# A vision tower layer on one core: the class token's output product on VectorE, masked queries on ScalarE, and the last group's attention in other PSUM banks

## What was changed

The class token's output product goes from TensorE to VectorE: 16 multiply-adds for each half of the columns (8 parts k, high and low), a few in each step, sum over the parts on each partition into cls_sum; one float32 product with ones sums over the partitions, for the first half in step 10 and for the second in the last step. The two halves are finished and stored apart, with the class token's variance in step 10. c2w and its copies go. The masked queries of groups 3 to 16 are made by ScalarE, as four activations, instead of one GpSimd operation. The attention of the last group goes to the banks Q and HT instead of F, so that it needn't wait for the rows of group 15, and the second half of those rows comes behind it on VectorE. The loop over steps 11 to 14 is written out.

```diff
-        FIRST = 11
-        PASSES = (LAST - 1 - FIRST) // 2
+        FIRST = 15
...
+        O_of = lambda n: (Q if one_of(n, LAST) else F)[:, 0:B * R * GV]
+        OT_of = lambda n: (HT if one_of(n, LAST) else F)[:, 768:1024].rearrange("p (q n) -> p q n", q=2)
...
 ... (gpsimd, step)
-                    if load:
-                        queries(i + 1)
+                    if one_of(i, 10):
+                        cls_scale_second()
...
-                    if attend and not load:
-                        cls_scale_second()
-                    if not attend:
-                        cls_whole()
 ... (scalar)
+                def queries(n):
+                    for r in range(R):
+                        m = a_.activation(QA[:, :, r, :], qkc[:, 0, :, :], ACT.Copy, scale=mask_q[:, r:r + 1])
+                        if r < R - 1:
+                            link(m)
+                    m.then_inc(s["qb_ready"], 1)
...
                     if load:
                         keys(i + 1)
+                        queries(i + 1)
                         values(i + 1)
 ... (tensor)
                 def cls_output(half_):
-                    (16 parts of 128x256 matmuls, twice: Q <- c2w, fh / fl)
+                    pe.wait_ge(s["htok_ready"], 11 if half_ == 0 else LAST)
+                    pe.wait_ge(s["cls_summed"], half_ + 1)
+                    mm(HT[:, 0:512], ones[:, :], cls_sum[:, :], start=True, stop=True).then_inc(s["cls_product"], 1)
...
                         queries_keys_hi(i + 1, 1 - u)
+                        if one_of(i, 10):
+                            cls_output(0)
                         queries_keys_lo(i + 1, 1 - u)
-                    if attend and not load:
-                        run(cls_output(0)).then_inc(s["cls_product"], 1)
                     if attend:
                         attention(i)
+                    if attend and not load:
+                        cls_output(1)
...
 ... (vector)
+                def cls_sums(half_, ns):
...
+                    for n in ns:
+                        part_ = (fh, fl)[n % 2][:, n // 2, at].bitcast(F32)
+                        column = c2[:, n // 2:n // 2 + 1]
+                        if n == 0:
+                            m = v.tensor_scalar(cls_sum[:, :], part_, column, None, ALU.mult)
+                        else:
+                            m = v.scalar_tensor_tensor(cls_sum[:, :], part_, column, cls_sum[:, :], ALU.mult, ALU.add)
...
+                def cls_step(i, place):
+                    if one_of(i, 2, 3, 4, 5, 6, 7, 8, 9) and place in (0, 3):
+                        cls_sums(0, [2 * (i - 2) + place // 3])
+                    if one_of(i, 10):
+                        cls_variance_second(place)
+                    if one_of(i, 11, 12, 13, 14):
+                        cls_sums(1, [4 * (i - 11) + place])
...
                     if attend:
                         scores(i)
                         weights(i)
+                    if attend:
+                        rows(i - 1, 1 - u, (0, 1) if load else (0,))
                     if not attend:
-                        cls_rows()
-                    if attend:
-                        rows(i - 1, 1 - u)
+                        cls_rows(1)
                         last_rows(i - 1, 1 - u)
...
+                    cls_step(i, 1)
                     if load:
                         queries_keys(i + 1)
                     if attend:
                         attention(i)
+                    cls_step(i, 2)
+                    if attend and not load:
+                        rows(i - 1, 1 - u, (1,))
                     if attend:
                         attended(i, u)
                     if ahead:
                         powers_second(i + 2)
+                    if one_of(i, 10):
+                        cls_rows(0)
                     if load:
                         values(i + 1)
                     if attend:
                         variance_second(i, htok[u])
+                    cls_step(i, 3)
```

More of the change, by code:

```diff
@@ L48, in held_by @@
     return before[-1] if before else None
-F1_FIRST, F1_SECOND, V_FIRST, CLS_SPLIT = 2, 16, 14, 8
+F1_FIRST, F1_SECOND, V_FIRST = 2, 16, 14
 C_ID, C_PERM, C_MV, C_MQ, C_MK, C_POW = 0, 128, 256, 260, 264, 268
@@ L182, in tower @@
         QA = sb("QA", [P, B, R, D])
-        with ExitStack() as under_keys:
-            c2w = sb("c2w", [P, K, 2, N], F32R, under_keys)
         KB = sb("KB", [P, B, 2, D])
-        sb("keys_rest", [P, B * 2 * D])
+        cls_sum = sb("cls_sum", [P, 512])
         pm, pt = sb("pm", [P, R, K, C]), sb("pt", [P, R, K, C])
@@ L191, in tower @@
         xr, xi = (xc[:, i, :].rearrange("p (r c) -> p r c", r=R) for i in range(2))
-        cls_y, cls_lo = (t[0:C, :, :, :].rearrange("p r k c -> p (r k c)") for t in (pm, pt))
+        cls_y = cls_sum[0:C, :]
         qt = pt[:, :, :, :].rearrange("p r k c -> p (r k c)")[:, 0:R * P].rearrange("p (r a b) -> p r a b", r=R, a=8)
@@ L204, in tower @@
         c1h, c1l = (sb(n, [P, K], F32R) for n in ("c1h", "c1l"))
-        c2p = sb("c2p", [P, K, 2], F32R)
         c2 = sb("c2", [P, K])
@@ L280, in tower @@
                  c_ready hi2_done lo2_done otok_read var2_ready h2b_ready f0_done f1_done y0_done y_ready
-                 y_out filled cls_var cls_biased cls_split cls_added cls_ready cls_spread cls_product cls_moved cls_rows cls_out f2_done y2_done dve_passed sp_passed pe_passed dve_chain act_chain pool_chain""".split()
+                 y_out filled cls_var cls_biased cls_split cls_added cls_summed cls_product cls_rows cls_out f2_done y2_done dve_passed sp_passed pe_passed dve_chain act_chain pool_chain""".split()
         s = {n: sem(n) for n in names}
@@ L309, in steps @@
                 step(i, i % 2)
[L310 to L317, removed]
+            for i in range(FIRST, LAST + 2):
                 step(i, i % 2)
@@ L373, in store, with store_cls @@
                                      E[C * r:C * r + C, :]).then_inc(s["y_out"], 16)
-                def store_cls():
-                    wait("cls_rows", 4)
-                    sp.dma_start(out[:, 0, :], cls_y).then_inc(s["cls_out"], 16)
+                def store_cls(half_):
+                    wait("cls_rows", half_ + 1)
+                    sp.dma_start(out[:, 0, 512 * half_:512 * half_ + 512], cls_y).then_inc(s["cls_out"], 16)
                 def load_wq(k):
@@ L412, in step @@
                         load_x(i + 2)
-                    if not attend:
-                        store_cls()
+                    if one_of(i, 11):
+                        store_cls(0)
                     if attend and later(i, 2):
                         store(i - 1)
+                    if not attend:
+                        store_cls(1)
                     if not attend:
@@ L423, in _ @@
                 sp.wait_ge(s["y_out"], 64 * (LAST - 1) + 3 * 64)
-                sp.wait_ge(s["cls_out"], 16)
+                sp.wait_ge(s["cls_out"], 2 * 16)
             @block.gpsimd
@@ L573, in scale_second @@
                     g.tensor_tensor(t, t, ffn_bias[:, :], ALU.add).then_inc(s["h2b_ready"], 1)
[L575 to L580, removed]
                 def cls_scale_second():
@@ L717, in attended_hi @@
                         a_.activation(hh[w][:, ks, :], hw[w][:, ks, :], ACT.Copy).then_inc(s["hi2_done"], 1)
[L719 to L729, removed]
                 def seed(n):
@@ L870, in step @@
                     attend, load, ahead = parts(i)
-                    if attend and not load:
-                        cls_columns()
                     if attend:
@@ L884, in step @@
                     if not attend:
-                        cls_low(0)
-                        cls_low(1)
                         store_last(act, (2, 3))
@@ L889, in step @@
                         keys(i + 1)
+                        queries(i + 1)
                         values(i + 1)
-                steps(act, start, step, link, 2 * 4)
+                steps(act, start, step, link, 2 * 7)
             @block.tensor
@@ L1016, in attention @@
                     pe.wait_ge(s["vb_ready"], n + 1)
-                    if later(n, 2):
+                    if one_of(n, LAST):
+                        pe.wait_ge(s["qk_evac"], LAST + 1)
+                    elif later(n, 2):
                         pe.wait_ge(s["y0_done"], n - 1)
+                    of_n = O_of(n).rearrange("p (b r g) -> p b r g", b=B, r=R)
                     for i in range(B * S):
                         b, q = i // S, i % S
-                        m = mm(O[32 * q:32 * q + 32, b, :, :].rearrange("p r g -> p (r g)"),
+                        m = mm(of_n[32 * q:32 * q + 32, b, :, :].rearrange("p r g -> p (r g)"),
                                ET[:, 16 * (q % 2) + 2 * b + q // 2, :], VB[:, B * q + b, :, :].rearrange("p r g -> p (r g)"), start=True, stop=True)
@@ L1028, in attention_turned @@
                     pe.wait_ge(s["ot_ready"], n + 1)
-                    if later(n, 2):
```

(79 more changed lines are left out.)

## The computation

```
h = 2 Re(sum_n C (A-1)/log A * A^t)          # x gives C: 32 images x 64 rows, 64 modes, 1024 elements
h = concat(cls_tok, h)                        # 32 x 65 x 1024; the class token is the same in all images
h = h + attention(layernorm(h))               # per token: 32 x 32 scores between d and e over the heads
h = h + layernorm(h) @ W.T + bias + experts   # the low-rank experts are folded into W
```

## Where the time went without the edit

| | |
|---|---|
| time, median of 3 runs | 512.47 us (511.58 to 514.02) |
| the profiled execution: its time, its span | 512.16 us, 510.4 us |
| busy: TensorE, VectorE, ScalarE, GpSimd | 490.2, 395.6, 204.5, 248.8 us |
| granted TensorE clock, mean | 0.993 |
| a step of a group, between two starts of the scores (428.52, 454.27) | 25.75 us |
| VectorE in the last attention: reciprocal, product, transposition | 0.36, 0.42, 0.66 us |
| VectorE idle in the step at 454 to 472 us: before the scores, the second half of E, the evacuation of qk, the sum into hw | 0.79, 1.00, 2.27, 0.60 us |
| TensorE, float32 product of 256 columns (T<-ot,cst) | 0.43 us |

### Profiler output for the unedited kernel

How to read it: one execution, slowest core, us unless ns; L and a number is a source line. 1 busy time by engine, 2 the same in 40 slices (tenths; PEclk the granted TensorE clock), 3 DMA queues, 4 the chain that set the end, 5 groups by cost and what they waited for, 6 DMA issues and landing times.

```text
span 510.4 us, 12881 instructions
## 1 busy us (share of the span) xinstructions
PE 490.2 (96%) x5373; PEld 445.6 (87%) x5373; DVE 395.6 (78%) x513; ACT 204.5 (40%) x260; POOL 248.8 (49%) x196
## 2 busy tenths in 40 slices
PE   4989899989999999999999999999999999999997
PEld 2435577889999999999999999999999999999997
DVE  6998983798878787778787867777787877776784
ACT  5355723624151645151515452424242525252520
POOL 0137971416766637386758273716261626250324
PEclk9979999999999999999999999999999999999999
DMA  8983001011212130303030212131212120202111
GB/s 342 406 334 103 12 3 34 22 42 44 54 30 66 28 69 22 73 13 74 21 84 14 63 32 63 33 64 33 63 32 64 32 61 31 57 26 56 29 44 51
DMA packets 50538, 34.75 MB, mean 68 GB/s; under 512 B 36120, under 2 KB 44696, under 8 KB 49976
## 3 DMA queue, kind: packets, MB, share of 16 engines
q1 hardware_dynamic: 50200, 33.77, 23.2%
q10 hardware_dynamic: 288, 0.26, 0.2%
HBM read 21.30 MB, written 12.73 MB: 67 GB/s over the span
## 4 chain that ended last, share of the span: by engine, by line
PE 84%; DVE 7%; DMA 4%; issue 2%; ACT 2%; POOL 1%; SPq 0%; DVEq 0%; ACTq 0%
PE F L911 32%; PE Q L911 25%; PE T L929 6%; PE T L972 3%; PE HT L938 3%; PE F L1075 3%; DMA qk_scratch<-qk 2%; PE Q L1044 2%; PE HT L1075 1%; PE F L1021 1%; PE T L1034 1%; PE F L1032 1%; DMA qkc<-qk_scratch 1%; PE T L1075 1%; DMA lora_a<-in_fa 1%
## 5 line engine op out<-in xcount | busy, mean ns | idle before, releaser
L911 PE MATMUL F<-fh,hh 128*128 128x256 f32 x504 | 104.2, 288 | 0.0
L911 PE MATMUL F<-fl,hh 128*128 128x256 f32 x504 | 101.1, 281 | 0.0
L911 PE MATMUL Q<-wh,hh 128*128 128x256 f32 x384 | 89.2, 297 | 0.0
L560 POOL TENSOR_TENSOR QA<-qkc,cst 128x1024 f32<-128x1024 f32 x16 | 34.0, 2123 | 112.9 <-DMA qkc<-qk_scratch 87.4
L911 PE MATMUL Q<-wl,hh 128*128 128x256 f32 x384 | 83.1, 282 | 0.0
L911 PEld LDWEIGHTS F<-fh,hh 128*128 128x128 f32 x504 | 77.3, 188 | 2.5
L911 PEld LDWEIGHTS F<-fl,hh 128*128 128x128 f32 x504 | 77.6, 188 | 0.0
L911 PE MATMUL F<-fh,hl 128*128 128x256 f32 x504 | 67.7, 287 | 0.0
L717 ACT ACTIVATE hh<-hw 128x512 fp32r<-128x512 f32 x32 | 20.2, 633 | 116.1 <-DVE hw L1390 114.6
L911 PEld LDWEIGHTS Q<-wh,hh 128*128 128x128 f32 x384 | 63.4, 189 | 1.1
L911 PEld LDWEIGHTS Q<-wl,hh 128*128 128x128 f32 x384 | 63.4, 188 | 0.4
(11 more groups left out here) (248 smaller groups left out, 873.3 us busy)
## 6 DMA issues: line engine op xcount, KB each, us to landing
out_rows<-E SPq DMA_DIRECT2D x60, 128.0 KB, 2.1
stage<-in_wt SPq DMA_DIRECT2D x4, 1024.0 KB, 11.7
ring<-in_wq SPq DMA_DIRECT2D x8, 512.0 KB, 12.2
qk_scratch<-qk SPq DMA_DIRECT2D x16, 256.0 KB
qkc<-qk_scratch SPq DMA_DIRECT2D x32, 128.0 KB, 2.7
wsum<-in_wkv SPq DMA_DIRECT2D x1, 2048.0 KB, 19.6
xc<-in_x SPq DMA_DIRECT2D x32, 64.0 KB, 2.3
lora_a<-in_fa SPq DMA_DIRECT2D x1, 1024.0 KB, 4.9
```

Source lines behind the costliest of these rows:

```text
L560: g.tensor_tensor(QA[:, :, :, :], qkc[:, 0, :, :].unsqueeze(2).to_broadcast([P, B, R, D]), mask_q.unsqueeze(1).unsqueeze(3).to_broadcast([ ...
L911: m = mm(dst[:, at:at + 256], take(t, k), a[:, k, cols.start + at:cols.start + at + 256], start=(n == 0 and at == 0), stop=(n == 3 * K - 1 ...
```

## Timing with the edit

The edit cost 1.1% of the run time.

| | before | after |
|---|---|---|
| time, median | 512.46 us (511.58 to 514.02, 6 runs) | 518.12 us (515.77 to 520.01, 6 runs) |
| ratio | | 1.0114, 95% interval 1.0092 to 1.0136 |
| the profiled execution: time, span | 512.16, 510.4 us | 518.58, 516.8 us |
| start to the second full group's scores | 115.1 us | 115.4 us |
| from there to the last scores | 364.9 us | 373.5 us |

A forecast was written before the change was run, and what follows sets the result against it. TensorE, busy for 96% of the span, was taken to bound the kernel. 512.5 - 4.0 + 6.5 + 0.4 + 0.9 - 0.3 = 516.0, taken as 515.3 us, within 510.0 to 518.5.

The forecast's parts named there:

- the late transfers need not recur so often: Steps where qk's transfer came late, five of 14: expected less often, so 515.3 us was taken instead of the summed 516.0.
- what follows the earlier start in the last step is the same: Last step: after TensorE's output product starts 4.0 us earlier, the rest was to run as before, keeping the gain.
- the sums cost 0.4 us: VectorE's 32 sums of some 0.6 us fall into its waits; those between attention and hw delay 0.1 in four steps.
- The queries behind the keys on ScalarE: Groups 3 to 16: scores can start 3.3 us after the keys' start, losing 0.15 typically, 1.2 when late; 6.5 in all.
- The last step starts its product 4.0 us earlier: Last step: the first hh half is there at 491.5, where the last output product had started at 495.5; 4.0 us gained.
- The product with ones in step 10: Step 10: the product with ones was to add 0.9 us.
- the loop's edges: At the edges of the loop 0.3 us was to be given back.
- The way to the other side: Transfers late in no step, ScalarE's queries cost only 2 us: 511.5, or 509.5 if TensorE's queue gains from freed GpSimd.

## Looking back

### Why the prediction had the right side and half of the size

The kernel became 5.7 us slower (518.12 against 512.46 us, ratio 1.0114), and the main cause is the masked queries on ScalarE. In the changed kernel TensorE waited 7.1 us in eight steps for QA, the masked queries, ahead of the scores; before it had been 0.8 us. The queries moved alone, on the kernel before, cost the whole of it (518.2 against 512.0 us, 1.0125). Moved back in the changed kernel, with the class token's bias ahead of them on GpSimd, they left 514.06 us (1.0039); the rest is the sums on VectorE, which take longer there, as said below.

The prediction said 515.3 us, slower, from a sum of 516.0. The steps that failed are three: that the late transfers need not recur so often, that what follows the earlier start in the last step is the same, and that the sums cost 0.4 us. Step by step:

- **The queries behind the keys on ScalarE make the scores wait, 6.5 us over 14 steps.** The mechanism held. Two activations for the keys and four for the queries take 3.1 us, while GpSimd had made the queries in about 2 us beside the keys. A typical step had 3.0 to 3.2 us from the keys' start to the scores and loses next to nothing; a step in which qk's way through DRAM was late had 2.1 to 2.6 us, and there the whole difference shows (1.38 us of wait in one). The size came out (6.3 us more of waits in the profile, 6.2 us when moved alone) partly by luck: the scores can start 3.2 us after the keys and not 3.3, with which the steps before the change give 5.2 us, and two more groups were late than before.
- **"As the late transfers need not recur so often, I take 515.3".** This step failed: it took 0.7 us off a sum of rows without a reason in the trace. The same five groups were late again, and two more; four of the five (3, 7, 9 and 11) were late in all nine profiles of this case, and seven others in none. All the late ones but group 16 are odd, and the kernel writes odd and even groups to two DRAM areas in turn; whether that has to do with it wasn't tested, and why such a write takes 0.5 to 1.7 us longer stays open.
- **The last step starts its product 4.0 us earlier, and what follows it is the same.** The first half held to the tenth (11.6 us from the last scores instead of 15.6). The second failed in the profiled execution: TensorE stood still for 0.6 and 1.7 us on the way, the granted clock then was 0.50 for 3.4 us, and 1.5 us of the gain went. The 64 matmuls that the change removed had kept TensorE busy in those waits, at a clock of 1.00. The fall isn't certain: three of six profiles with the same waits kept the full clock and had the step at 26.5 to 26.6 us instead of 28, against 30.4 before the change.
- **The sums fall into VectorE's waits and cost 0.4 us.** Sized too small, as one took 0.75 us where 0.6 was taken, and four stand in each of the steps 11 to 14, which took 26.0 us without their waits for QA instead of 25.75 to 25.84: 0.9 us in four steps. With 28 of the 32 left out, the changed kernel took 517.14 us, about 1 us less, a difference within the noise. With the queries on GpSimd the sums cost 3.6 us (514.06 against 510.49), since a sum that starts while a GpSimd product is running takes up to 1.77 us. So the cost of the queries on ScalarE depends on the sums: 6.7 us without them (517.14 less 510.49), about 4 with them (518.12 less 514.06), because the move also frees the sums from GpSimd's products. The two prices don't add up.
- **The product with ones in step 10 adds 0.9 us, the loop's edges give 0.3 back.** The first held: with the sums out and the queries on GpSimd that step took 27.2 us instead of 26.4. Of the second no trace was seen; steps 11 to 13 took 25.7 to 25.8 us there, as they had in the loop.

In the profiled execution, then, 6.3 us of waits for QA, 0.8 in step 10, 0.9 in steps 11 to 14 and 0.6 spread over the other nine (not attributed) make the 8.6 us of the fourteen steps; less 2.5 in the last step, plus 0.3 in the start, that is 6.4. The sum had 3.5, so it missed 2.9: the clock (1.5), steps 11 to 14 and the spread (1.1 over its 0.4), the start (0.3) and the loop's edges (0.3), less 0.3 on the waits and step 10. The forecast, 0.7 below the sum, missed the median by 2.8 only because this execution lies about as much above the median difference (6.4 against 5.7). The way to the other side that was named, transfers late in no step, didn't come.

### What to carry to other kernels

An operation that runs beside another on an idle engine is free only in parallel: before moving it behind that other one, add both durations and compare with the shortest time from their input's arrival to their reader's start, over all steps and not in the typical one. If some steps are late, see which, and whether the same ones are late in another profile, before taking them for chance. Work taken out of an in-order queue at a place where it had been filling a wait gives back less than its length, and may cost the clock of what follows. Where VectorE gets operations with two SBUF inputs, look at what GpSimd runs at the same moment; and when undoing a part of a change, keep the order of all that others wait for.

### What the runs showed of the hardware that was not expected

- A VectorE scalar_tensor_tensor of 128x512 float32 with two SBUF inputs takes 0.75 us. Where it started in the first 0.2 us of a GpSimd tensor_tensor it took 1.47 to 1.77 us and ended 0.54 to 0.56 us behind it. A GpSimd tensor_tensor of 128x512 that started behind the sum took 1.62 to 1.85 us instead of 1.3.
- TensorE's granted clock fell to 0.50 for about 3.4 us around or behind waits of 0.6 and 1.7 us with 0.9 us of work between them, in three of six profiles with those waits, and was 1.00 in that part in the one profile in which 19 matmuls filled them. With 28 of the sums left out of the changed kernel it also fell for 3.4 us in the middle of the kernel, as a wait of 2.1 us ended.
- The wait from the issue of qk's write to the next DMA on it was 3.2 us in most steps and 3.7 to 4.9 us in the others, with the same bytes, and the late ones came in the same groups from profile to profile.
